# Contiguous scores, grouped products, a split GpSimd share, and row sums reordered through DRAM, in a graph convolution with attention

## The chip, the cores and the metric

The kernel runs on one core of one Trainium2 chip. A core has TensorE (PE, matmuls), VectorE (DVE), ScalarE (ACT), GpSimd (POOL) and SyncE (SP), which here issues most transfers; all work on their own queues and meet at semaphores. The metric is the device time of one execution in microseconds: three runs gave 1207.43, 1208.03 and 1208.35, median 1208.03.

## The reference

```python
x = _layernorm(x + relu(adj @ x @ W0.T + b0))          # layer 0, x is 4096 x 256, adj 4096 x 4096
q, k, v = x @ Wq.T + bq, x @ Wk.T + bk, x @ Wv.T + bv   # layer 1
a = q @ k.T / sqrt(256) + adj + adj
x = _layernorm(x + softmax(a, axis=-1) @ v)
```

All is float32. adj is dense for the kernel: 4096 x 4096 numbers, 64 MB, read once for each layer.

## The kernel before, in words

Each matmul operand is kept as a rounded high part (HI) and the rest (LO), and a product is formed from HI*HI, HI*LO and LO*HI. Rows are worked on in 32 tiles of 128.

**First layer.** `y = x @ W0.T` is made and kept as `rhs_split`. Then for each tile 4 chunks of adj are loaded (`a_raw`), split by ScalarE (HI) and VectorE (LO), and multiplied (`aggregate`, L460 to L478): for each of the 32 blocks one matmul of 512 columns (adj HI against y HI and LO side by side) and one of 256 (adj LO against y HI). They stand in groups of two and two. VectorE adds bias and residual and takes the row statistics, GpSimd runs three Newton steps for the reciprocal root and scales the rows (`normalise`).

**Between the layers** x is transposed to `x1T_split`, z (the folded query-key product) and v are projected.

**Second layer.** For each tile t four chunks c of 1024 scores are made (`score`, L549): z tile against `x1T_split`, three passes over two halves of the features, two PSUM banks of 512 per chunk, 48 matmuls per tile. The moving operand is read in 16 runs of 32 columns (a `rearrange` with the quadrant `a` outside `w`), so that the scores stand in PSUM in the order that the later transpose wants. VectorE adds adj and takes the maximum in one instruction of 1024 columns (`add_adj`, L931), then the maximum over the row (`whole_max`, its last instruction L951). ScalarE takes the exponential (L746), with row sums per chunk in `row_sum_of`. The rows of the scores stand in an order other than that of the output ("score order" and "tile order"), because the transposition of P is done in two parts: SyncE deals the probabilities, in four transfers a chunk (`deal`, L358), to other partitions in `dealt`, and VectorE transposes blocks of 32 x 32 (`transpose_p`, L953). ScalarE rounds the result in two halves (L753), GpSimd (L1174) and VectorE (L806) each take the LO part of one half (`pT_lo`), and TensorE multiplies with v (`attend`, L572): for each of 32 blocks 512 columns with HI and 256 with LO, alternating. The row sums must change from score order to tile order too: TensorE does it with a matmul by a permutation (`move_sums`, L565 to L570), VectorE sums and inverts them (`invert_sum`, L969).

The order is written out by hand for each engine, one tile a step. TensorE (`step`, L595) goes: scores 0 of tile t+1, product 2 of tile t-1, scores 1, product 3, `move_sums(t)`, scores 2, product 0 of t, scores 3, product 1. VectorE (L995) goes: LO of chunk 3 of t-1, add 0 of t+1, transpose 0 of t, LO 0, add 1, transpose 1, residual and statistics of t-1, LO 1, add 2, transpose 2, LO 2, add 3, maximum of t+1, `invert_sum(t)`, transpose 3. SyncE's queue (`feed`, L367) is in order as well: deal 0, z tile, residual, deal 1, adj, deal 2, adj, deal 3, two of adj; each waits for what it needs and holds up what is behind it. GpSimd takes its halves of chunks 0 to 2, then the whole `finish` of the tile before (Newton steps, scaling, store of out), then its half of chunk 3.

## Time and profile before

| engine | busy us | share of span | instructions |
|---|---|---|---|
| PE matmul | 1172.8 | 97% | 6266 |
| PE weight load | 999.5 | 83% | 6266 |
| DVE | 810.7 | 67% | 1384 |
| ACT | 496.5 | 41% | 741 |
| POOL | 600.5 | 50% | 1086 |

The profiled execution took 1209.78 us, its span from first to last instruction is 1208.1 us; the mean granted TensorE clock was 0.992 of full speed. The DMA engines' packets took 75.2% of 16 engines' span on the main queue. Busy shares are means over stages with different limits: the first layer ends near 400 us, the second begins near 450 us. The modelled ends of matmuls overlap, so that a TensorE that is busy all the time can still be held back a little.

### The profile page before, as it was taken

Reading aid. Unit: us, or ns where it says so; the run is one execution under the profiler, and the core shown is the slowest. Engines: PE = TensorE matmul, PEld = TensorE weight load, DVE = VectorE, ACT = ScalarE, POOL = GpSimd, SP = SyncE. Lnnn points to the kernel's source line nnn. Section 1 sums busy time; section 2 is a strip of 40 time slices with the busy share of each in tenths; the row PEclk is TensorE's granted clock in tenths of the full one; section 3 lists DMA queues with packets and bytes.
Section 4 is the critical chain, followed back from the end, with each engine's and each line's share of the span. In section 5 each row is a group of like instructions: output and inputs, shape, how many; then the busy total and the mean of one; then the engine's idle time right before and its main releaser. Section 6 shows DMA issues by size and latency. Waiting matters only on the chain.

```text
span 1208.1 us, 22226 instructions
## 1 busy us (share of the span) xinstructions
PE 1172.8 (97%) x6266; PEld 999.5 (83%) x6266; DVE 810.7 (67%) x1384; ACT 496.5 (41%) x741; POOL 600.5 (50%) x1086
## 2 busy tenths in 40 slices
PE   7999999999999998999999999999999999999985
PEld 7888888888888876888888888888888888888864
DVE  6766556656655885767667767767767767767764
ACT  6533433433332762443443343343343343343341
POOL 0277777777778520343444444444444444443443
PEclk9999999999999999999999999999999999999997
DMA  8666676676664688799899899789898789888872
GB/s 263 217 218 222 231 226 216 222 234 213 223 231 150 174 236 213 199 215 208 189 210 213 192 216 206 200 219 205 201 214 217 194 213 211 200 211 210 205 168 50
DMA packets 153000, 249.33 MB, mean 206 GB/s; under 512 B 16560, under 2 KB 111536, under 8 KB 152976
## 3 DMA queue, kind: packets, MB, share of 16 engines
q1 hardware_dynamic: 148416, 236.58, 75.2%
q0 software_dynamic: 4560, 12.46, 3.2%
q8 instruction: 12, 0.20, 0.1%
q14 instruction: 12, 0.10, 0.0%
HBM read 160.89 MB, written 20.97 MB: 151 GB/s over the span
## 4 chain that ended last, share of the span: by engine, by line
PE 55%; DVE 1%; issue 1%; POOL 1%; DMA 0%; ACT 0%; SPq 0%; ACTq 0%; DVEq 0%; POOLq 0%
PE o_bank L581 18%; PE o_bank L583 9%; PE s_pair L410 9%; PE s_pair L412 9%; PE s_pair L411 9%; DVE pT_split L806 0%; DMA dealt<-scores 0%; POOL pT_split L1174 0%; PE t_bank L569 0%; ACT pT_split L753 0%; DVE pT L958 0%; DVE scores L936 0%; SPq L364 0%; POOL normed L1119 0%; DVE pT_last L958 0%
## 5 line engine op out<-in xcount | busy, mean ns | idle before, releaser
L581 PE MATMUL o_bank<-rhs_split,pT_split 128*128 128x512 f32 x1024 | 366.4, 396 | 10.7 <-DVE pT_split L806 6.4
L1174 POOL TENSOR_TENSOR pT_split<-pT,pT_split 128x512 fp32r<-128x512 f32 x126 | 163.2, 1295 | 375.9 <-ACT pT_split L753 375.1
L473 PE MATMUL o_bank<-rhs_split,a_split 128*128 128x512 f32 x1024 | 321.7, 395 | 0.0
L583 PE MATMUL o_bank<-rhs_split,pT_split 128*128 128x256 f32 x1024 | 288.4, 282 | 0.0
L753 ACT ACTIVATE pT_split<-pT 128x512 fp32r<-128x512 f32 x252 | 145.4, 624 | 328.0 <-DVE pT L958 323.7
L581 PEld LDWEIGHTS o_bank<-rhs_split,pT_split 128*128 128x128 f32 x1024 | 193.5, 189 | 58.8 <-POOL pT_split L1174 12.7
L476 PEld LDWEIGHTS o_bank<-rhs_split,a_split 128*128 128x128 f32 x1024 | 192.4, 188 | 45.5
L679 ACT ACTIVATE a_split<-a_raw 128x1024 fp32r<-128x1024 f32 x128 | 135.5, 1061 | 207.8 <-DMA a_raw<-in_adjT 161.9
L806 DVE TENSOR_TENSOR pT_split<-pT,pT_split 128x512 fp32r<-128x512 f32 x126 | 128.8, 1022 | 118.9 <-ACT pT_split L753 118.9
L410 PE MATMUL s_pair<-x1T_split,z_tile 128*128 128x512 f32 x512 | 206.8, 404 | 1.7 <-DVE row_max_of L936 1.0
L958 DVE STREAM_TRANSPOSE pT<-dealt 128x1024 f32<-128x1024 f32 x126 | 156.5, 1242 | 74.3 <-DMA dealt<-scores 69.4
L412 PE MATMUL s_pair<-x1T_split,z_tile 128*128 128x512 f32 x512 | 204.2, 399 | 0.0
L411 PE MATMUL s_pair<-x1T_split,z_tile 128*128 128x512 f32 x512 | 203.9, 398 | 0.0
L476 PE MATMUL o_bank<-rhs_split,a_split 128*128 128x256 f32 x1024 | 201.2, 278 | 0.0
L583 PEld LDWEIGHTS o_bank<-rhs_split,pT_split 128*128 128x128 f32 x1024 | 195.3, 191 | 5.0
L746 ACT ACTIVATE scores<-scores,exp_bias 128x1024 f32<-128x1024 f32 x128 | 145.8, 1141 | 110.4 <-DVE exp_bias L951 110.4
L936 DVE CUSTOM_DVE_ANT_0 scores<-s_pair,adj_ring 128x1024 f32<-128x1024 f32 x128 | 155.5, 1215 | 10.9 <-DMA adj_ring<-in_adj 7.7
L473 PEld LDWEIGHTS o_bank<-rhs_split,a_split 128*128 128x128 f32 x1024 | 155.9, 189 | 0.0
L806 DVE TENSOR_TENSOR a_split<-a_raw,a_split 128x1024 fp32r<-128x1024 f32 x128 | 148.5, 1220 | 1.5 <-ACT a_split L679 1.4
L410 PEld LDWEIGHTS s_pair<-x1T_split,z_tile 128*128 128x128 f32 x512 | 96.2, 188 | 24.7 <-DVE row_max_of L936 1.3
L412 PEld LDWEIGHTS s_pair<-x1T_split,z_tile 128*128 128x128 f32 x512 | 96.2, 188 | 24.6
L411 PEld LDWEIGHTS s_pair<-x1T_split,z_tile 128*128 128x128 f32 x512 | 96.5, 189 | 18.9
(111 smaller groups left out, 1081.2 us busy)
## 6 DMA issues: line engine op xcount, KB each, us to landing
a_raw<-in_adjT SPq DMA_DIRECT2D x128, 512.0 KB, 6.0
adj_ring<-in_adj SPq DMA_DIRECT2D x128, 512.0 KB, 5.3
dealt<-scores SPq DMA_DIRECT2D x512, 128.0 KB, 4.1
z_scratch<-z_stage SPq DMA_DIRECT2D x32, 256.0 KB, 3.2
z_tile<-z_scratch SPq DMA_DIRECT2D x32, 256.0 KB, 4.1
x_raw<-in_xT SPq DMA_DIRECT2D x8, 512.0 KB, 4.3
resid<-in_x SPq DMA_DIRECT2D x32, 128.0 KB, 2.3
x_scratch<-normed POOLq DMA_DIRECT2D x32, 128.0 KB, 2.3
```

The source lines that it names most:

```text
L410: pe.matmul(bank, left(HI), right(HI), start=first, stop=False)
L411: pe.matmul(bank, left(HI), right(LO), start=False, stop=False)
L412: return pe.matmul(bank, left(LO), right(HI), start=False, stop=last)
L473: pe.matmul(o_bank[slot][:, :], a_split[:, slot, c, HI, cols], rhs_split[:, jt, :, :], start=(jt == 0), stop=False)
L476: done = pe.matmul(o_bank[slot][:, D:2 * D], a_split[:, slot, c, LO, cols], rhs_split[:, jt, HI, :], start=False, stop=(jt == TILES - 1))
L581: pe.matmul(o_bank[slot][:, :], pT_split[:, piece % 4, HI, k, :], rhs_split[:, jt, :, :], start=(jt == 0), stop=False)
L583: done = pe.matmul(o_bank[slot][:, D:2 * D], pT_split[:, piece % 4, LO, k, :], rhs_split[:, jt, HI, :], start=False, stop=(jt == TILES - 1))
L746: act.activation(s, s, ACT.Exp, bias=exp_bias[:, slot, :], scale=2.0, accum_out=row_sum_of[:, slot, c:c + 1]).then_inc(p_ready, 1)
L806: return dve.tensor_tensor(out, whole, hi.bitcast(F32), ALU.subtract)
L936: dve.tensor_tensor_reduce(out=scores[:, slot, c * SCW:(c + 1) * SCW], in0=s_pair[c % 2].rearrange("p b n -> p (b n)"), in1=adj_ring[:, c ...
L958: dve.transpose(turned[:, :, :].rearrange("p w (q i) -> p q w i", q=QUADS), dealt[:, c % DR].rearrange("p q (w i) -> p q w i", i=S)).then_ ...
L1174: pool.tensor_tensor(pT_split[:, PP * c % 4, LO], turned[:, 0:GT], pT_split[:, PP * c % 4, HI].bitcast(F32), ALU.subtract).then_inc(pT_lo_ ...
```

## The change

Five things, in one diff. (1) `score` reads its moving operand contiguously and writes PSUM in 16 runs of 32 columns instead; adj comes in a matching order from the host, and scores are counted per bank (`SB` = 8 a tile) instead of per chunk. (2) `add_adj` works bank by bank, two instructions of 512 columns in place of one of 1024. (3) Products are grouped: in the first layer eight of 512 columns and then eight of 256, in the second four and four, and in the second layer the group of 256 alone waits for the LO part. (4) GpSimd's `normalise` is split in `newton` and `scale_rows`; the Newton steps stand ahead of its half of chunk 2, scaling and store behind it. (5) The matmul of the sums is gone; SyncE stores the sums of a tile to DRAM behind deal 3 and loads them in the other row order behind deal 0 of the next tile, and VectorE inverts them just ahead of the residual.

```diff
-                need(pe, s_ready, SC * t + c - 1)
                 for b in range(2):
+                    need(pe, s_ready, SB * t + 2 * c + b - 3)
                     for h in range(HALVES):
-                        done = three_passes(s_bank[2 * (c % 2) + b],
+                        done = three_passes(s_bank[2 * (c % 2) + b].rearrange("p (a w j) -> p w a j", a=QUADS, j=S),
                                             lambda part: z_tile[:, slot, part, h, :],
-                                            lambda part: x1T_split[:, h, part, :].rearrange(
-                                                "p (c w a j) -> p c a w j", c=SC, w=WC, a=QUADS, j=S
-                                            )[:, c, b * QUADS // 2:(b + 1) * QUADS // 2, :, :],
+                                            lambda part: x1T_split[:, h, part, c * SCW + b * BANK:
+                                                                   c * SCW + (b + 1) * BANK]
+                                            .rearrange("p (w a j) -> p w a j", a=QUADS, j=S),
                                             h == 0, h == HALVES - 1)
-                done.then_inc(s_product, 1)
+                    done.then_inc(s_product, 1)
...
-                chunk_ready(pe, t, c)
                 for piece in range(PP * c, PP * (c + 1)):
+                    need(pe, pT_hi, HC * t + piece + 1)
                     for k in range(GT):
-                        jt = piece * GT + k
-                        pe.matmul(o_bank[slot][:, :], pT_split[:, piece % 4, HI, k, :], rhs_split[:, jt, :, :],
-                                  start=(jt == 0), stop=False)
+                        pe.matmul(o_bank[slot][:, :], pT_split[:, piece % 4, HI, k, :],
+                                  rhs_split[:, piece * GT + k, :, :], start=(piece == 0 and k == 0), stop=False)
+                    need(pe, pT_lo_dve if piece % PP else pT_lo_pool, SC * t + c + 1)
+                    for k in range(GT):
                         done = pe.matmul(o_bank[slot][:, D:2 * D], pT_split[:, piece % 4, LO, k, :],
...
-                move_sums(t, slot)
...
+            def store_sums(t, slot):
+                sp.dma_start(sums_dram[t], row_sum_of[:, slot]).then_inc(sum_stored[slot], 16)
+
+            def load_sums(i, slot):
+
+                sp.wait_ge(sum_stored[slot], 16 * (i + 1))
+                sp.dma_start(sums_moved[:, slot], sums_dram[2 * i + slot].rearrange("(i q) c -> q i c", q=QUADS)
+                             ).then_inc(sum_loaded[slot], 16)
...
-                hold(dve, "vector", s_product, SC * t + c + 1)
-                dve.tensor_tensor_reduce(out=scores[:, slot, c * SCW:(c + 1) * SCW],
-                                         in0=s_pair[c % 2].rearrange("p b n -> p (b n)"),
-                                         in1=adj_ring[:, c % AR, :],
+                for b in range(2):
+                    hold(dve, "vector", s_product, SB * t + 2 * c + b + 1)
+                    dve.tensor_tensor_reduce(out=scores[:, slot, c * SCW:(c + 1) * SCW]
+                                             .rearrange("p (a n) -> p a n", a=QUADS)[:, :, b * P:(b + 1) * P],
+                                             in0=s_bank[2 * (c % 2) + b].rearrange("p (a n) -> p a n", a=QUADS),
...
-                dve.wait_ge(sum_moved, t + 1)
-                dve.tensor_reduce(row_sum[:, :], t_bank[slot][:, 0:SC], AX_X, ALU.add).then_inc(sum_found, 1)
+                dve.wait_ge(sum_loaded[slot], 16 * (i + 1))
+                dve.tensor_reduce(row_sum[:, :], sums_moved[:, slot, :], AX_X, ALU.add).then_inc(sum_found, 1)
...
+            def turn(t, i, slot, again):
+                pT_lo(t, 0)
+                pT_lo(t, 1)
+                newton(TILES + 2 * i + slot, slot)
+                pT_lo(t, 2)
+                finish(i, slot, again)
+                pT_lo(t, 3)
```

What stands on VectorE in the loop of the second layer, from the second addition of adj to the residual: names read out<-in, and `ISA scores,row_max_of` is the addition with its maximum. Before:

```order
L936 ISA scores,row_max_of<-s_pair,adj_ring 128x1024
L936 ISA row_max_of 128x1
L247 ISA
L958 STREAM_TRANSPOSE pT<-dealt 128x4x8x32
L978 ISA
L979 REGISTER_ALU
L980 REGISTER_ALU
L981 REGISTER_ALU
L982 SCALAR_TENSOR_TENSOR acc<-o_bank,inv_sum,resid 128x256
```

Now, at the same place:

```order
L938 ISA scores,row_max_of<-s_pair,adj_ring 128x4x128
L938 ISA row_max_of 128x1
L244 REGISTER_ALU
L938 ISA scores,row_max_of<-s_pair,adj_ring 128x4x128
L938 ISA row_max_of 128x1
L249 REGISTER_ALU
L962 STREAM_TRANSPOSE pT<-dealt 128x4x8x32
L975 REGISTER_ALU
L976 TENSOR_REDUCE row_sum<-sums_moved 128x1
L978 RECIPROCAL inv_sum<-row_sum 128x1
L984 REGISTER_ALU
L987 SCALAR_TENSOR_TENSOR acc<-o_bank,inv_sum,resid 128x256
```

The addition is two instructions with a read of the accumulator each, and the reduce and the reciprocal have moved here from behind the row's maximum.

On SyncE, from deal 0 of a tile to deal 1, before:

```order
L364 DMA dealt<-scores 32x4x256 x4
L372 ISA
L373 ISA
L373 DMA z_tile<-z_scratch 128x512
L375 REGISTER_ALU
L376 ISA
L376 DMA resid<-x_bv_scratch 128x256
L242 REGISTER_ALU
L364 DMA dealt<-scores 32x4x256 x4
```

And now:

```order
L365 DMA dealt<-scores 32x4x256 x4
L373 REGISTER_ALU
L374 ISA
L374 DMA sums_moved<-sums_scratch 128x1x4
L384 ISA
L385 ISA
L385 DMA z_tile<-z_scratch 128x512
L387 REGISTER_ALU
L388 ISA
L388 DMA resid<-x_bv_scratch 128x256
L244 REGISTER_ALU
L365 DMA dealt<-scores 32x4x256 x4
```

The load of the sums stands ahead of the z tile, the residual and deal 1.

## Rows read from the trace of the kernel before

**Rows 1.** Tile views, early second layer: count, duration min/median/max ns, first and last start us

```profile
L951 DVE TENSOR_TENSOR exp_bias<-c_all,row_max x9: 159/160/161, 509.2 to 693.5; 128x1 f32<-128x1 f32 x9
...
L569 PE MATMUL t_bank<-row_sum_of,to_tile x16: 168/210/253, 521.2 to 679.8; 128*128 128x4 f32 x16
```

**Rows 2.** The same tile views over the rest of the second layer

```profile
L951 DVE TENSOR_TENSOR exp_bias<-c_all,row_max x19: 159/159/161, 716.4 to 1125.2; 128x1 f32<-128x1 f32 x19
...
L569 PE MATMUL t_bank<-row_sum_of,to_tile x36: 167/210/253, 725.3 to 1111.4; 128*128 128x4 f32 x36
```

**Rows 3.** Timeline, VectorE, one turn: start us, us, engine, line, form [idle <-releaser]

```profile
716.38 0.16 DVE L951 TENSOR_TENSOR exp_bias<-c_all,row_max 128x1 f32<-128x1 f32 x1
716.46 0.15 DVE L971 TENSOR_REDUCE row_sum<-t_bank 128x1 f32<-128x4 f32 x1
...
716.85 1.25 DVE L958 STREAM_TRANSPOSE pT<-dealt 128x1024 f32<-128x1024 f32 x1
...
723.19 1.25 DVE L958 STREAM_TRANSPOSE pT<-dealt 128x1024 f32<-128x1024 f32 x1 [1.97 <-DMA dealt<-scores]
...
728.16 1.23 DVE L958 STREAM_TRANSPOSE pT<-dealt 128x1024 f32<-128x1024 f32 x1
...
731.59 0.69 DVE L806 TENSOR_TENSOR pT_split<-pT,pT_split 128x512 fp32r<-128x512 f32 x1
732.20 1.22 DVE L936 CUSTOM_DVE_ANT_0 scores<-s_pair,adj_ring 128x1024 f32<-128x1024 f32 x1
733.34 0.08 DVE L936 DVE_READ_ACCUMULATOR2_ANT row_max_of<- 128x1 f32 x1
...
738.90 0.16 DVE L951 TENSOR_TENSOR exp_bias<-c_all,row_max 128x1 f32<-128x1 f32 x1
```

**Rows 4.** Timeline, TensorE, around the matmul of the row sums

```profile
702.30 0.28 PE L583 MATMUL o_bank<-rhs_split,pT_split 128*128 128x256 f32 x1
...
702.88 0.40 PE L411 MATMUL s_pair<-x1T_split,z_tile 128*128 128x512 f32 x1
...
705.24 0.40 PE L412 MATMUL s_pair<-x1T_split,z_tile 128*128 128x512 f32 x1
```

**Rows 5.** Timeline, TensorE, projections of v (256) and z (512)

```profile
441.64 0.28 PE L412 MATMUL s_pair<-w_split,x1T_split 128*128 128x256 f32 x1
...
444.15 0.28 PE L412 MATMUL s_pair<-w_split,x1T_split 128*128 128x256 f32 x1
...
445.38 0.39 PE L412 MATMUL o_bank<-x1T_split,w_split 128*128 128x512 f32 x1
...
447.43 0.39 PE L412 MATMUL o_bank<-x1T_split,w_split 128*128 128x512 f32 x1
```

**Rows 6.** Timeline, TensorE, first layer's products

```profile
199.63 0.63 PE L473 MATMUL o_bank<-rhs_split,a_split 128*128 128x512 f32 x2
...
205.21 0.63 PE L473 MATMUL o_bank<-rhs_split,a_split 128*128 128x512 f32 x2
```

**Rows 7.** Timeline of SyncE's issues (start us, us), and tile view of dealt

```profile
721.22 0.34 SPq L376 DMA_DIRECT2D resid<-x_bv_scratch  x1
721.75 2.49 SPq L364 DMA_DIRECT2D dealt<-scores  x4
...
DMA to landing us min/median/max: 3.3/4.6/5.6
```

**Rows 8.** Timeline, GpSimd, last share of a tile

```profile
720.96 1.30 POOL L1174 TENSOR_TENSOR pT_split<-pT,pT_split 128x512 fp32r<-128x512 f32 x1
```

**Rows 9.** Timeline, VectorE, end of the program

```profile
1191.01 1.37 DVE L806 TENSOR_TENSOR pT_split<-pT_last,pT_split 128x512 fp32r<-128x512 f32 x1 [0.97 <-ACT pT_split L753]
1195.78 0.48 DVE L982 SCALAR_TENSOR_TENSOR acc<-o_bank,inv_sum,resid 128x256 f32<-128x256 f32 x1 [3.40 <-PE o_bank L583]
```

**Rows 10.** Source and tile views of ScalarE's reads of PSUM

```profile
L711 ACT ACTIVATE z_raw<-s_pair,bz_col x14: 1172/1184/1197, 395.4 to 441.1; 128x512 f32<-128x512 f32 x14
...
L701 ACT ACTIVATE x1T_split<-t_bank x16: 578/588/599, 387.8 to 443.3; 128x512 fp32r<-128x512 f32 x8, 128x512 f32 x8
```

More of the change, by code:

```diff
@@ L65, with two_layers @@
 AX_X = mybir.AxisListType.X
-def two_layers(nc, xT, x, adjT, adj, w0T, wq, wk, wvT, b0, bq, bk, bv, eye, to_tile_in,
-               to_score_in, out):
+def two_layers(nc, xT, x, adjT, adj, w0T, wq, wk, wvT, b0, bq, bk, bv, eye, to_score_in, out):
     z_dram = nc.dram_tensor("z_scratch", (TILES, P, 2, HALVES, P), F32, kind="Internal").ap()
     x1_dram = nc.dram_tensor("x1_scratch", (TILES, P, D), F32, kind="Internal").ap()
+    sums_dram = nc.dram_tensor("sums_scratch", (TILES, P, SC), F32, kind="Internal").ap()
     x1b_dram = nc.dram_tensor("x1_bv_scratch", (TILES, P, D), F32, kind="Internal").ap()
@@ L219, in two_layers @@
         pv_done = sem("pv_done")
-        sum_moved = sem("sum_moved")
+        sum_stored = [sem(f"sum_stored{i}") for i in range(2)]
+        sum_loaded = [sem(f"sum_loaded{i}") for i in range(2)]
         sum_found = sem("sum_found")
@@ L370, in feed @@
                 deal(t, slot, 0)
+                if not first:
+                    load_sums(i - 1 + slot, 1 - slot)
                 if ahead >= 2:
-                    sp.wait_ge(s_product, SC * (t + 1))
+                    sp.wait_ge(s_product, SB * (t + 1))
                     sp.dma_start(z_tile[:, slot].bitcast(F32), z_dram[t + 2]).then_inc(z_loaded[slot], 16)
@@ L466, in aggregate @@
                     pe.wait_ge(a_ready, AC * t + c + 1)
-                    for j in range(0, JA, 2):
-                        for part in (HI, LO):
-                            for jj in (j, j + 1):
-                                jt = c * JA + jj
-                                cols = slice(jj * P, (jj + 1) * P)
-                                if part == HI:
-                                    pe.matmul(o_bank[slot][:, :], a_split[:, slot, c, HI, cols],
-                                              rhs_split[:, jt, :, :], start=(jt == 0), stop=False)
-                                else:
-                                    done = pe.matmul(o_bank[slot][:, D:2 * D], a_split[:, slot, c, LO, cols],
-                                                     rhs_split[:, jt, HI, :], start=False, stop=(jt == TILES - 1))
+                    for j in range(JA):
+                        pe.matmul(o_bank[slot][:, :], a_split[:, slot, c, HI, j * P:(j + 1) * P],
+                                  rhs_split[:, c * JA + j, :, :], start=(c == 0 and j == 0), stop=False)
+                    for j in range(JA):
+                        done = pe.matmul(o_bank[slot][:, D:2 * D], a_split[:, slot, c, LO, j * P:(j + 1) * P],
+                                         rhs_split[:, c * JA + j, HI, :], start=False,
+                                         stop=(c == AC - 1 and j == JA - 1))
                     done.then_inc(a_used, 1)
@@ L1006, in step @@
                     add_adj(*ahead, 2)
+                invert_sum(*behind)
                 residual(*behind)
@@ L1175, in pT_lo @@
                                    pT_split[:, PP * c % 4, HI].bitcast(F32), ALU.subtract).then_inc(pT_lo_pool, 1)
-            def pieces(t):
-                for c in range(SC - 1):
-                    pT_lo(t, c)
-            pieces(0)
-            pT_lo(0, 3)
-            pieces(1)
-            finish(0, 0, False)
-            pT_lo(1, 3)
-            pieces(2)
-            finish(0, 1, False)
-            pT_lo(2, 3)
-            pieces(3)
-            finish(1, 0, True)
-            pT_lo(3, 3)
-            with pool.Fori(2, TILES // 2 - 1) as i:
-                pieces(2 * i)
-                finish(i - 1, 1, True)
-                pT_lo(2 * i, 3)
-                pieces(2 * i + 1)
-                finish(i, 0, True)
-                pT_lo(2 * i + 1, 3)
-            pieces(TILES - 2)
-            finish(TILES // 2 - 2, 1, True)
-            pT_lo(TILES - 2, 3)
+            def turn(t, i, slot, again):
[5 more added lines that the diff above has]
+                pT_lo(t, 3)
+            for c in range(SC):
+                pT_lo(0, c)
+            turn(1, 0, 0, False)
+            turn(2, 0, 1, False)
+            turn(3, 1, 0, True)
+            with pool.Fori(2, TILES // 2 - 1) as i:
+                turn(2 * i, i - 1, 1, True)
+                turn(2 * i + 1, i, 0, True)
+            turn(TILES - 2, TILES // 2 - 2, 1, True)
             for c in range(SC):
                 pT_lo(TILES - 1, c, pT_last[c % 2])
+            newton(2 * TILES - 2, 0)
             finish(TILES // 2 - 1, 0, True)
@@ L1219, in score_order, with bank_order @@
         return a.reshape(TILES, QUADS, S, -1).transpose(0, 2, 1, 3).reshape(a.shape)
+    def bank_order(a):
+        return a.reshape(-1, SC, QUADS, 2, WC // 2, S).transpose(0, 1, 3, 2, 4, 5).reshape(a.shape)
     x, adj = tile_order(x), tile_order(adj)
@@ L1240 @@
             adj_tiled.reshape(TILES, P, AC, JA, P).transpose(0, 4, 2, 3, 1)).reshape(TILES, P, AC, ACW),
[L1241 removed]
+        "adj": np.ascontiguousarray(bank_order(score_order(adj))).reshape(TILES, P, N),
         "w0T": features_first(L0_gnn_W),
```

59 lines of the change are left out of this document (28 added, 31 removed).

## The prediction, made before the change was run

> **What bounds the kernel now.** Read first the table of busy shares: TensorE is busy 97% of the span, everything else at most 67%, which suggests that only TensorE's work counts. The period of a row tile tells another story. In the second layer each tile has one pair of the sums' matmuls (L569). Over eight tiles early in the stage (16 records, two per tile) their starts go from 521.2 to 679.8, seven periods, so 22.66 us; that is TensorE alone, with no wait. VectorE's last instruction of a tile's maximum (L951) comes at 509.2 to 693.5 over nine tiles, eight periods, 23.04 us [rows 1]. So VectorE's cycle is longer than TensorE's and TensorE's head start melts, tile by tile. In the rest of the stage both have the same period: 18 periods in 408.8 us, 22.71 us, for VectorE, and 17 in 386.1 us, 22.71 us, for TensorE [rows 2]. TensorE shows as full there because the modelled ends of matmuls overlap, but it is being held to VectorE's pace. Two loops of nearly the same length stand side by side.
>
> VectorE's loop is read from one turn of its timeline [rows 3]. From the bias of tile t+1 (716.38) to its first transpose (723.19) 6.81 us pass, and the wait in that row names the transfer dealt<-scores: this is exponential, four deal transfers, landing, and VectorE has 1.97 us to spare. From there to the next bias (738.90) 15.71 us pass, in which VectorE either works or waits for ScalarE's rounding of what it has just transposed. Nothing in this turn waits for TensorE. So whatever is put on VectorE between its first transpose and the bias lengthens the loop one for one, and what TensorE saves does not shorten it.
>
> **TensorE's part of the change.** The sums' matmul goes: from the last product before it (702.30) to the second matmul after it (702.88) 0.58 us pass [rows 4]; without it this is one 256-column step (0.1195, below) and one 512-column step (0.236), so 0.22 us goes per tile, 7 us in all 32. The scores now read contiguous columns: today's strided 512-column matmul comes every 0.236 us (702.88 to 705.24, ten steps) [rows 4]; the same three passes over contiguous columns in the projection of z come every 0.228 us (445.38 to 447.43, nine steps) [rows 5]. 48 of them per tile give 0.39 us, 12.6 us in all. What the permuted write to PSUM costs no row shows; the near row is the read side, 0.008 us for the same sixteen runs of 32, so between a gain of 0.39 us and nothing per tile if it only moves to the other side. I take the gain. TensorE's own step would be 22.66 - 0.22 - 0.39 = 22.05 us. The whole 20 us would count only if VectorE kept up.
>
> Grouping the products by half: in the first layer a pair of products takes 5.58 us / 16 = 0.349 us in groups of two and two (199.63 to 205.21) [rows 6]. Long runs of one kind come every 0.228 us (512) and 0.1195 us (256; 441.64 to 444.15, 21 steps) [rows 5], together 0.347 us. 1024 pairs at 0.0015 us give -1.5 us; the other end is the same the other way. I take -1. In the second layer it changes no pace that counts, but LO products wait for less, which matters only in the tail.
>
> **VectorE's part.** The addition of adj is split in two of 512 columns. Today 1024 columns take 1.14 us from start to next start (732.20 to 733.34), and a 512-column instruction 0.61 us (731.59 to 732.20) [rows 3]: two are 1.22 us, +0.08 us. If the halves did not overlap with their accumulator reads at all it could be 1.54 us, +0.40; below nothing it can't go, since the columns are the same. I take 0.08, since these are the same pipeline's rows. Three of the four additions lie in the loop's tight part: +0.24 us. The fourth lies in the slack of 1.97 us and is free.
>
> The inversion of the sums (reduce and reciprocal) takes 0.39 us (716.46 to 716.85) [rows 3]. Before, it stands right behind the bias, in the slack before the first transpose: free. Now it stands behind the second transpose, ahead of the residual, in the tight part: +0.39 us, full price. Its data are no matter: the sums' load is issued behind deal 0, some 9 us earlier.
>
> SyncE gets two more transfers per tile. The store stands behind deal 3, where it is ahead of nothing urgent. The load stands between deal 0 and the z tile, so everything to deal 1 moves by one issue, 0.53 us (721.22 to 721.75). The last of deal 1's four parts is issued at about 723.6 (721.75 + 2.49 less a quarter of it) and lands 3.3 to 5.6 us later, median 4.6 [rows 7], so near 728.2; the transpose that needs it starts at 728.16 without a wait [rows 3], so it had landed by then. With +0.53 it lands by 728.7, against a need at 728.24, moved by one split addition. So a wait of 0 to 0.5 us, and up to 1.1 if the small packets cost a second issue's worth; I take 0.10. Queued behind it are the residual, the rest of the tile and, by the bias, the next exponential.
>
> GpSimd: its share of the last chunk today starts at 720.96, straight behind the store of out [rows 8], and TensorE's fourth chunk comes as it ends. With Newton steps moved ahead of the third chunk, that last share can start some 2 us sooner. That gives TensorE slack which it doesn't need, and the first transpose waits for the deals, later than GpSimd ends. The store of out is issued earlier too: part one of the loop could get shorter or longer by some 0.3 us, for which no row speaks either way; I take 0.
>
> **Sum.** Per loop +0.24 +0.39 +0.10 = +0.73 us, 22.71 to 23.44, and TensorE at 22.05 idles 1.4 us of it. 30 loops: +21.9. The first tile's four additions: +0.3. First layer: -1. Tail: today the last half of the last chunk ends at 1192.38 (1191.01 + 1.37) and the residual starts at 1195.78, after 8 pairs of products, 2.8 us [rows 9]; now only four 256-column products, 0.5 us, are left behind that half: -2.3; the sums' load ahead of the second last deals puts back 0.6. Together +19.5 on the profiled execution's 1209.8, so 1229.3; the median of the runs is 1.8 lower, which gives 1227.5, say 1228.
>
> **Rivals.** (a) The deals land sooner. The store of out leaves the time in which deal 0 is under way, so part one shrinks. For it: that part swings, and both loops are near. Against: the same bytes then run just ahead of deal 0. It decides from the point where deal 0 lands 0.65 us earlier (19.5 / 30); with 1.4 us or more TensorE is the bound and the time is 1228 - 30 x 1.39 = 1186. Faster case: 1186 to 1205.
> (b) The gains of landing and the price of VectorE cancel: 1208.
> (c) The sums' 16-byte pieces hold up deal 1 by the full 1.1 us, or the halves of an addition don't overlap (3 x 0.32 us). Either adds 1.0 us to the loop: 1228 + 30 = 1258. For it: deal 1 has next to no margin; against: only 2 KB are moved.
> (d) Writing PSUM in runs slows the matmul. ScalarE's reading of PSUM in such runs takes 1184 ns, and 588 ns for as many contiguous ones [rows 10]. If TensorE's write doubled likewise, from 0.228 to 0.456 us, its step would be 22.05 + 48 x 0.228 = 33.0 us, 1208 + 30 x 10.3 = 1517. It decides from (23.44 - 22.05) / 48 = 0.029 us per matmul, so from 0.257 us on. Against: the strided read costs only 0.008 us now.
> By the Trainium skill, "PSUM — Partial Sum Buffer", Specifications (TRN2), any non-contiguous access pattern there slows matmuls significantly. No row here has a matmul that writes so, and the read side's 0.008 us is not significant; if the rule held at full weight, (d) would be the case.
>
> **Chances.** Forecast 0.62, its own range 1216 to 1242 (0.3 us per loop either way and the ends). (a) 0.13, (b) 0.07, (c) 0.14, (d) 0.04. A change under 0.2% can't be told from none. Faster 0.13, same 0.07, slower 0.80. The range 1207 to 1252 leaves out most of (a), the far end of (c), and (d).
>
> **What would show it.** Right: the bias's period near 23.4 us, TensorE's starts with gaps of some 1.4 us per tile, reduce and reciprocal in the place between second transpose and residual at 0.39 us, the two halves of an addition in 1.2 us, no wait for TensorE on VectorE. Wrong: a period of 22.1 us (then TensorE is the bound and rival a holds), a wait for dealt before the second transpose of over 0.5 us (c), or scores matmuls every 0.26 us or more (d).

## The result and the profile after

The changed kernel takes 1236.25 us (median of five runs, 1235.57 to 1236.58); the kernel before, measured beside it, took 1207.43 us (five runs, 1205.58 to 1208.35). The ratio is 1.024, with a 95% interval of 1.0226 to 1.0254: slower by 28.8 us. 1228 had been forecast, 1207 to 1252 as the range. The profiled execution took 1236.58 us with a span of 1234.9 us, against 1208.1 before.

The engine table of the changed kernel, busy us with share of the span and instructions:

```profile
PE 1182.5 (96%) x6202; PEld 987.0 (80%) x6202; DVE 848.9 (69%) x1640; ACT 496.1 (40%) x741; POOL 605.0 (49%) x1086
```

TensorE has 64 matmuls fewer and looks almost as full as before, VectorE has 256 instructions and 38 us more. As before, the shares do not tell what bounds the kernel; the period of a tile does. Tile view of the last instruction of a row's maximum over the same stretch of the second layer, count, duration, first and last start, of the kernel before:

```profile
L951 DVE TENSOR_TENSOR exp_bias<-c_all,row_max x28: 159/159/161, 509.2 to 1125.2; 128x1 f32<-128x1 f32 x28
```

and of the changed kernel:

```profile
L955 DVE TENSOR_TENSOR exp_bias<-c_all,row_max x27: 159/160/161, 510.9 to 1127.0; 128x1 f32<-128x1 f32 x27
```

27 periods in 616.0 us are 22.81 us, 26 in 616.1 us are 23.70: +0.88 us a tile. One turn of VectorE in the changed kernel, which answers to [rows 3] (timeline: start, us, engine, line, operation, form, idle time before it and its releaser):

```profile
724.36 0.16 DVE L955 TENSOR_TENSOR exp_bias<-c_all,row_max 128x1 f32<-128x1 f32 x1
724.56 1.25 DVE L962 STREAM_TRANSPOSE pT<-dealt 128x1024 f32<-128x1024 f32 x1
...
731.49 1.25 DVE L962 STREAM_TRANSPOSE pT<-dealt 128x1024 f32<-128x1024 f32 x1 [1.78 <-DMA dealt<-scores]
...
735.32 0.68 DVE L938 CUSTOM_DVE_ANT_0 scores<-s_pair,adj_ring 128x512 f32<-128x512 f32 x1
735.93 0.08 DVE L938 DVE_READ_ACCUMULATOR2_ANT row_max_of<- 128x1 f32 x1
735.93 0.68 DVE L938 CUSTOM_DVE_ANT_0 scores<-s_pair,adj_ring 128x512 f32<-128x512 f32 x1
736.54 0.08 DVE L938 DVE_READ_ACCUMULATOR2_ANT row_max_of<- 128x1 f32 x1
736.54 1.23 DVE L962 STREAM_TRANSPOSE pT<-dealt 128x1024 f32<-128x1024 f32 x1
737.70 0.11 DVE L976 TENSOR_REDUCE row_sum<-sums_moved 128x1 f32<-128x4 f32 x1
737.85 0.16 DVE L978 RECIPROCAL inv_sum<-row_sum 128x1 f32<-128x1 f32 x1
738.25 0.48 DVE L987 SCALAR_TENSOR_TENSOR acc<-o_bank,inv_sum,resid 128x256 f32<-128x256 f32 x1 [0.24 <-DVE inv_sum L978]
...
740.53 0.68 DVE L807 TENSOR_TENSOR pT_split<-pT,pT_split 128x512 fp32r<-128x512 f32 x1
...
744.89 1.49 DVE L807 TENSOR_TENSOR pT_split<-pT,pT_split 128x512 fp32r<-128x512 f32 x1 [1.30 <-ACT pT_split L754]
...
748.13 0.16 DVE L955 TENSOR_TENSOR exp_bias<-c_all,row_max 128x1 f32<-128x1 f32 x1
```

The loop has the same shape, and the reader can see each addition to it. The split addition takes 1.22 us in two starts 0.61 apart (735.32 to 736.54). Behind the second transpose (736.54) the residual starts 1.71 us later (738.25), with the reduce, the reciprocal and 0.24 us of waiting for the reciprocal's result between them. Nothing waits for TensorE.

Means of the turn's stretches over tiles 2 to 29, worked out from the same timeline in both traces:

| stretch on VectorE | before | after | change |
|---|---|---|---|
| end of bias to transpose 0 (exponential, deal, landing) | 6.93 | 6.61 | -0.32 |
| transpose 0 to transpose 1 | 4.98 | 5.25 | +0.27 |
| transpose 1 to residual | 1.16 | 1.74 | +0.58 |
| residual to LO 1 | 2.27 | 2.30 | +0.03 |
| LO 1 to transpose 2 | 1.75 | 1.85 | +0.10 |
| transpose 2 to end of LO 2 | 3.91 | 4.02 | +0.11 |
| end of LO 2 to end of next bias | 1.82 | 1.91 | +0.09 |
| sum | 22.82 | 23.68 | +0.86 |

Of the whole span's +26.8 us, the bias of tile 1 comes 0.6 us earlier (481.4 against 482.0), the 30 turns from there to the bias of tile 31 (1195.4 against 1169.3) bring 26.7, of which the first alone (bias of tile 1 to that of tile 2, 29.5 us against 27.2) brings 2.3, and the tail from that bias to the end, 38.9 us before and 39.5 now, brings 0.6.

TensorE in the changed kernel, start and us as before: the last scores of a chunk, and the product behind them:

```profile
755.82 0.39 PE L424 MATMUL s_pair<-x1T_split,z_tile 128*128 128x512 f32 x1
756.05 0.39 PE L425 MATMUL s_pair<-x1T_split,z_tile 128*128 128x512 f32 x1
756.27 0.39 PE L426 MATMUL s_pair<-x1T_split,z_tile 128*128 128x512 f32 x1
756.61 0.74 PE L583 MATMUL o_bank<-rhs_split,pT_split 128*128 128x512 f32 x2
```

The scores come every 0.2305 us on the mean (0.2365 before, [rows 4]), so the write to PSUM in runs costs next to nothing, and in this turn the product starts 0.34 us after the matmul before it, where 0.23 is the step when nothing waits. The waits of TensorE in the same stretch (engine, line, what it waited for: us in total, times, longest):

```profile
PE o_bank L583 <- ACT pT_split L754: 8.3, 19, 0.7
PE o_bank L587 <- POOL pT_split L1182: 1.9, 11, 0.2
```

That is 0.4 us a tile, less than is really lost. Over the 28 turns of the table, 3.02 us pass on the mean from the first product of a chunk to the next scores, and 2.88 from there to the next product; where nothing waits (a later kernel, below) these are 2.78 and 2.77. Four times the difference is 1.4 us a tile.

### The profile page after: what moved, and what is told of

Its sections match the earlier page's. It is cut to its first block and busy times, and to the rows that moved or that the text cites. A ratio compares the mean times of both kernels' runs of the same rounds, so it can differ in the third digit from the quotient of the medians.

```text
span 1234.9 us, 23020 instructions
## 1 busy us (share of the span) xinstructions
PE 1182.5 (96%) x6202; PEld 987.0 (80%) x6202; DVE 848.9 (69%) x1640; ACT 496.1 (40%) x741; POOL 605.0 (49%) x1086
## 5 line engine op out<-in xcount | busy, mean ns | idle before, releaser
L583 PE MATMUL o_bank<-rhs_split,pT_split 128*128 128x512 f32 x1024 | 282.2, 397 | 15.1 <-ACT pT_split L754 14.8
L482 PE MATMUL o_bank<-rhs_split,a_split 128*128 128x512 f32 x1024 | 256.6, 392 | 0.0
L807 DVE TENSOR_TENSOR pT_split<-pT,pT_split 128x512 fp32r<-128x512 f32 x126 | 153.2, 1216 | 118.8 <-ACT pT_split L754 118.8
L583 PEld LDWEIGHTS o_bank<-rhs_split,pT_split 128*128 128x128 f32 x1024 | 182.1, 190 | 56.6 <-ACT pT_split L754 14.6
L482 PEld LDWEIGHTS o_bank<-rhs_split,a_split 128*128 128x128 f32 x1024 | 184.1, 189 | 32.9
L424 PE MATMUL s_pair<-x1T_split,z_tile 128*128 128x512 f32 x512 | 201.1, 393 | 2.9 <-DVE row_max_of L938 2.9
L425 PE MATMUL s_pair<-x1T_split,z_tile 128*128 128x512 f32 x512 | 201.1, 393 | 0.0
L426 PE MATMUL s_pair<-x1T_split,z_tile 128*128 128x512 f32 x512 | 200.9, 392 | 0.0
L587 PEld LDWEIGHTS o_bank<-rhs_split,pT_split 128*128 128x128 f32 x1024 | 151.1, 190 | 58.1 <-POOL pT_split L1182 40.5
L587 PE MATMUL o_bank<-rhs_split,pT_split 128*128 128x256 f32 x1024 | 171.9, 290 | 10.1 <-POOL pT_split L1182 4.6
L938 DVE CUSTOM_DVE_ANT_0 scores<-s_pair,adj_ring 128x512 f32<-128x512 f32 x256 | 165.3, 681 | 10.2 <-PE s_pair L426 4.9
L485 PEld LDWEIGHTS o_bank<-rhs_split,a_split 128*128 128x128 f32 x1024 | 139.7, 190 | 10.0
L485 PE MATMUL o_bank<-rhs_split,a_split 128*128 128x256 f32 x1024 | 142.8, 282 | 0.0
L426 PEld LDWEIGHTS s_pair<-x1T_split,z_tile 128*128 128x128 f32 x512 | 96.1, 188 | 21.1
```

Source lines behind the costliest of these rows:

```text
L424: pe.matmul(bank, left(HI), right(HI), start=first, stop=False)
L425: pe.matmul(bank, left(HI), right(LO), start=False, stop=False)
L426: return pe.matmul(bank, left(LO), right(HI), start=False, stop=last)
L482: pe.matmul(o_bank[slot][:, :], a_split[:, slot, c, HI, j * P:(j + 1) * P], rhs_split[:, c * JA + j, :, :], start=(c == 0 and j == 0), sto ...
L485: done = pe.matmul(o_bank[slot][:, D:2 * D], a_split[:, slot, c, LO, j * P:(j + 1) * P], rhs_split[:, c * JA + j, HI, :], start=False, sto ...
L583: pe.matmul(o_bank[slot][:, :], pT_split[:, piece % 4, HI, k, :], rhs_split[:, piece * GT + k, :, :], start=(piece == 0 and k == 0), stop= ...
```

## The experiments

Each ratio is to the kernel before on the same chip, and of each the row of the bias in the same view is shown where the period is the verdict. Between the fastest and the slowest run of one kernel there are 1 to 5 us, and the interval of a ratio is some 2 us to either side, so that two kernels whose intervals overlap are told apart only by their traces.

**1. Old scores in the changed kernel.** The strided read, the contiguous write and the single addition of 1024 columns come back; everything else stays as changed.

```diff
-                        done = three_passes(s_bank[2 * (c % 2) + b].rearrange("p (a w j) -> p w a j", a=QUADS, j=S),
+                        done = three_passes(s_bank[2 * (c % 2) + b],
...
-                for b in range(2):
-                    hold(dve, "vector", s_product, SB * t + 2 * c + b + 1)
...
+                hold(dve, "vector", s_product, SB * t + 2 * c + 2)
+                dve.tensor_tensor_reduce(out=scores[:, slot, c * SCW:(c + 1) * SCW],
```

> The changed kernel with the scores and the addition of adj as before (strided moving operand, plain PSUM write, one addition of 1024 columns); all the rest as changed. Theory A, VectorE's loop sets the pace: the matmuls of the scores get slower (0.230 to 0.236 us each), the additions cheaper (two of 0.61 us to one of 1.14, with what hangs on it 0.27 us a loop), so the kernel gets faster in spite of slower matmuls: period of the bias 23.68 to 23.4 us, time 1236 - 8 = 1228. Theory B, TensorE sets the pace: 48 x 0.006 x 31 = 9 us slower, 1245.

1235.03 us, ratio 1.0234 (1.0216 to 1.0251). Both numbers fell. That TensorE's pace counts (theory B) is out: with the slow scores back nothing got slower. But the stretches with the three single additions got shorter by 0.31 us a turn (0.13, 0.10 and 0.08), and this came back as 0.22 us of later landing of deal 0 (6.83 us behind the bias, not 6.61) and 0.09 us on LO 2 (1.57 us, not 1.48): the period stayed at 23.66 against 23.68, and the 1.2 us of the medians lie within the intervals. The split additions show on VectorE's line, but this run gives them no price in time.

**2. Load and inversion of the sums early.** The load is issued ahead of deal 0, and reduce and reciprocal stand ahead of transpose 0, in VectorE's slack.

```diff
-                deal(t, slot, 0)
                 if not first:
                     load_sums(i - 1 + slot, 1 - slot)
+                deal(t, slot, 0)
...
                 add_adj(*ahead, 0)
+                invert_sum(*behind)
                 transpose_p(t, 0)
...
-                invert_sum(*behind)
                 residual(*behind)
```

> The changed kernel with the sums' load ahead of deal 0 instead of behind it, and their reduce and reciprocal ahead of the first transpose, in VectorE's idle time there. Theory A: 0.58 us (reduce, reciprocal and the wait for it) and 0.19 us (wait for deal 1) leave the loop, 23.68 to 22.9 us, 30 loops: 1236 - 23 = 1213. Rival: the loop grew by its transfers, which stay as many, so 1230 or more; or the load ahead of deal 0 holds deal 0 up by one issue of 0.5 us, which gives back 15 us: 1228.

1219.10 us, ratio 1.0104 (1.0087 to 1.0121). The direction holds, a quarter of the way is missing; the profiled execution was the fastest of the four, 1214.88. Its bias, 23.07 us a tile:

```profile
L955 DVE TENSOR_TENSOR exp_bias<-c_all,row_max x27: 158/159/160, 509.1 to 1108.8; 128x1 f32<-128x1 f32 x27
```

and its place behind transpose 1:

```profile
727.98 1.23 DVE L962 STREAM_TRANSPOSE pT<-dealt 128x1024 f32<-128x1024 f32 x1
729.14 0.43 DVE L987 SCALAR_TENSOR_TENSOR acc<-o_bank,inv_sum,resid 128x256 f32<-128x256 f32 x1
```

The residual follows the transpose by 1.16 us, as before the change, and no transpose 1 waits for its deal. Again 0.2 us came back ahead of transpose 0.

**3. The load alone early.** To part the two edits of experiment 2, the inversion stays in its tight place.

> The changed kernel with one issue moved: the load of the reordered sums stands ahead of deal 0's issues, not behind them. The reciprocal and the residual's division stay where the change put them. Theory A (of the two parts of the earlier run that moved both, the inversion's place was worth nearly all): the wait of 0.19 us for deal 1 goes, deal 0 lands 0.2 us later, as it did there, and the loop stays at 23.65 us: 1236 us, between 1230 and 1237. Rival (the place of the load was what cost): the loop falls to 23.05 us and the time to 1219 us.

1233.32 us, ratio 1.0219 (1.0202 to 1.0236). Theory A holds, the rival falls. Its waits of VectorE in the loop:

```profile
DVE pT L962 <- DMA dealt<-scores: 39.0, 26, 1.9
DVE acc L987 <- DVE inv_sum L978: 6.8, 26, 0.3
```

The 26 waits for dealt are deal 0's, one a tile. In the changed kernel this line has 41.7 us in 38 times: there deal 1 is late as well, now and then. The place of the load was worth 2.9 us (1236.25 to 1233.32; the intervals just overlap, and the mean turn goes from 23.68 to 23.55), that of the inversion, with the load already early, 14.2 (1233.32 to 1219.10).

**4. GpSimd's order alone, in the kernel before.** Newton steps ahead of GpSimd's half of chunk 2, scaling and store behind it. `turn` does LO 0, LO 1, the Newton steps, LO 2, scaling and store, LO 3.

```diff
-                pieces(2 * i)
-                finish(i - 1, 1, True)
-                pT_lo(2 * i, 3)
+                turn(2 * i, i - 1, 1, True)
```

> The kernel before with GpSimd's new order alone (Newton steps ahead of its half of chunk 2, scaling and the store of out behind it). Question: is it the earlier store of out that lets deal 0 land 0.3 us sooner in the changed kernel, and is it the Newton steps that lengthen LO 2 by 0.11 us? Theory A, yes to both: VectorE's loop 22.82 - 0.3 + 0.1 = 22.6 us, below TensorE's 22.66, so TensorE's pace from the start: 1207 - 2 = 1205. Rival, the landing of deal 0 has another cause: 22.9 us, 1207 + 3 = 1210.

1211.48 us, ratio 1.0048 (1.0032 to 1.0064), so slower by some 5.8 us: the rival, not theory A. VectorE's LO parts in one turn of this kernel, chunk 3 of one tile and chunks 0, 1 and 2 of the next:

```profile
717.53 1.38 DVE L806 TENSOR_TENSOR pT_split<-pT,pT_split 128x512 fp32r<-128x512 f32 x1 [1.30 <-ACT pT_split L753]
723.87 1.36 DVE L806 TENSOR_TENSOR pT_split<-pT,pT_split 128x512 fp32r<-128x512 f32 x1 [1.30 <-ACT pT_split L753]
729.72 0.69 DVE L806 TENSOR_TENSOR pT_split<-pT,pT_split 128x512 fp32r<-128x512 f32 x1
734.13 1.46 DVE L806 TENSOR_TENSOR pT_split<-pT,pT_split 128x512 fp32r<-128x512 f32 x1 [1.30 <-ACT pT_split L753]
```

and GpSimd beside the last of them:

```profile
733.60 0.19 POOL L1114 TENSOR_TENSOR rstd<-rstd,newton_a 128x1 f32<-128x1 f32 x1
733.74 1.29 POOL L1177 TENSOR_TENSOR pT_split<-pT,pT_split 128x512 fp32r<-128x512 f32 x1
```

GpSimd's share of chunk 2 no longer starts when its data are there, but when the last Newton step is over. VectorE's LO 2 ends with it: worked out over 28 turns, every LO part of VectorE during which GpSimd's share runs ends 0.55 us behind that share's end, in the kernel before, in the changed one and in this one alike (share to 735.03 here, LO 2 to 735.59). In the kernel before the share starts 0.48 us ahead of LO 2, here 0.27, and LO 2 takes 1.56 us on the mean in place of 1.37. LO 3 has the share beside it for the first time and goes from 0.69 to 1.38 us, in the slack ahead of transpose 0, where it costs nothing. Deal 0 lands 0.12 us sooner. The net is +0.06 us a turn, some 2 us in all. The two profiled executions differ by 1.2 us (spans of 1209.3 and 1208.1), which this covers; the rest of the 5.8, which is what the ratio gives (the medians differ by 4.6, 1211.48 to 1206.89), no view shows.

**5. The old order of GpSimd in the changed kernel**, the reverse of 4.

> The changed kernel with GpSimd's order as before (whole normalisation behind its half of chunk 2). Same question from the other side. Theory A: deal 0 lands 0.3 us later, LO 2 ends 0.11 us sooner: period 23.68 + 0.2 = 23.9, 1236 + 6 = 1242. Rival, the store of out has no part in it: 23.57, 1233.

1234.98 us, ratio 1.0231 (1.0214 to 1.0248): 1.3 us less than the changed kernel, which the intervals don't tell from none, and neither of the two numbers. LO 2 is back at 1.36 us, with the share 0.48 us ahead of it again, and deal 0 lands 0.20 us later, so little of the gain is left. One row shows a price of its own, TensorE's waits in the loop:

```profile
PE o_bank L587 <- POOL pT_split L1183: 29.8, 25, 1.6
```

With GpSimd's last share behind its whole `finish`, TensorE stands 1.2 us a tile for the LO part, and has that much to spare as long as VectorE sets the pace.

**6. VectorE's waits filled, in the changed kernel.** In each turn VectorE waits 1.3 us for ScalarE's rounding, right behind a transpose. Here addition 1 goes ahead of LO 0, and addition 3 and the maximum ahead of LO 2.

```diff
                 transpose_p(t, 0)
+                if not before_last:
+                    add_adj(*ahead, 1)
                 pT_lo(t, 0)
-                add_adj(*ahead, 1)
+                if before_last:
+                    add_adj(*ahead, 1)
...
                 transpose_p(t, 2)
-                if not before_last:
-                    pT_lo(t, 2)
                 add_adj(*ahead, 3)
                 whole_max(t + 1, 1 - slot)
-                if before_last:
-                    pT_lo(t, 2)
+                pT_lo(t, 2)
```

> The changed kernel with nothing but VectorE's order changed in the steady steps: addition 1 between transpose 0 and LO 0, addition 3 and the row's maximum between transpose 2 and LO 2, where VectorE waits for ScalarE for 1.3 us. Theory A: the loop loses over 2.5 us (two additions of 1.2 us go into waits, LO 2 goes behind the maximum) and falls below TensorE's own step of 22.2 us (48 x 0.230 + 32 x 0.348), so TensorE becomes the bound: 30 x (23.68 - 22.2) = 44 us less, 1192, and the contiguous scores pay at last. Rival, the transfers are the bound (deals and adj at 0.89 busy share): 1220 or more.

1191.80 us, ratio 0.9875 (0.9859 to 0.9892): as expected to 0.2 us, and faster than both kernels. Its waits of VectorE in the loop:

```profile
DVE pT L962 <- DMA dealt<-scores: 51.7, 59, 1.8
DVE scores L938 <- PE s_pair L426: 39.4, 69, 1.3
DVE pT_split L807 <- ACT pT_split L754: 36.4, 28, 1.3
```

The wait for ScalarE, 103.8 us in the changed kernel, is down to 36.4, and now VectorE waits for TensorE's scores: the bound has changed sides, at a period of 22.20 us. The addition put ahead also lets VectorE's LO part start when GpSimd's share is over or nearly so: LO 0 goes from 1.36 to 0.81 us on the mean, LO 2 from 1.48 to 0.71 (experiment 4 shows what lengthens them).

**7. The same order in the kernel before.**

> The kernel before with the same new order on VectorE. Theory A: there TensorE's own step of 22.66 us is the bound at once, and today it is held back by only 1.7 us over all tiles, so 1208 - 2 = 1206, somewhere in 1203 to 1207, and period 22.66 for both engines. Rival, VectorE's loop alone was the bound of before: 30 x 2 us less, 1150.

1204.70 us, ratio 0.9984 (0.9974 to 0.9993). Period 22.66 us, the kernel before's own TensorE step of [rows 1]:

```profile
L951 DVE TENSOR_TENSOR exp_bias<-c_all,row_max x28: 158/159/190, 508.9 to 1120.7; 128x1 f32<-128x1 f32 x28
```

The same reorder is worth 44 us in the changed kernel and 2 in the one before (1206.8 beside it). So 12.9 us (1204.70 to 1191.80) is what the change is worth to TensorE once VectorE keeps up. In 11 of this kernel's turns VectorE's LO 3 starts a little ahead of GpSimd's share, and not behind it; one of them on both engines:

```profile
535.35 2.03 DVE L806 TENSOR_TENSOR pT_split<-pT,pT_split 128x512 fp32r<-128x512 f32 x1 [1.30 <-ACT pT_split L753]
535.51 1.31 POOL L1174 TENSOR_TENSOR pT_split<-pT,pT_split 128x512 fp32r<-128x512 f32 x1
```

GpSimd's instruction takes no longer than elsewhere, and VectorE's again ends 0.56 us behind it, so that it takes 2.03 to 2.25 us. This lies in the slack ahead of transpose 0.

**8. Filled, with load and inversion early as well.**

> The changed kernel with both cures: additions in VectorE's waits, and the sums' load and inversion in its idle time. Theory A: with the additions moved TensorE already was the bound (22.2 us), so what took 20 us off alone (the early sums) now takes off nothing of the period: 1192, the same within 2 us. Rival, each cure is worth its own gain: 1192 - 17 = 1175.

1188.89 us, ratio 0.9849 (0.9833 to 0.9865), the fastest of all, and 3 us under what was expected. Of the 3.6 us between the two profiled executions the tail is 0.9 (38.8 us against 39.8 in experiment 6), 1.7 are there by the bias of tile 3, and 0.9 come from turns in which experiment 6 still loses a little. Nearly every period behind the bias of tile 3 is 22.19 us. One quarter of a tile on TensorE, from the first product of a chunk to the first score behind it and on to the next product:

```profile
753.33 1.07 PE L583 MATMUL o_bank<-rhs_split,pT_split 128*128 128x512 f32 x4
...
756.11 0.40 PE L424 MATMUL s_pair<-x1T_split,z_tile 128*128 128x512 f32 x1
...
758.88 1.07 PE L583 MATMUL o_bank<-rhs_split,pT_split 128*128 128x512 f32 x4
```

2.78 and 2.77 us, four of each 22.2: TensorE has no gap left.

**9. The same with the old scores** (the edit of experiment 1).

> As the run before, but with the strided scores and single additions of the kernel before. With TensorE as the bound the same undoing that was worth 1 us when VectorE was the bound must cost: 48 x 0.006 = 0.29 us a tile, period 22.2 + 0.3 = 22.5, 31 tiles: 1192 + 9 = 1201. Rival (the PSUM side costs as much as the SBUF side saved): 1192.

1200.45 us, ratio 0.9947 (0.993 to 0.9964), as expected. The contiguous read, worth nothing in experiment 1, is worth 11.6 us here. The period rises by 0.37 us, from 22.19 to 22.56: 0.28 of it on the scores (2.84 us for twelve, not 2.77) and 0.09 on the products, which the edit does not touch (2.803 us a chunk, not 2.780).

**10. The same as 8 with the products ungrouped** in both layers, as in the kernel before.

> The fastest kernel so far (contiguous scores, sums through DRAM read early, additions and the maximum in VectorE's waits) with the products of the transposed chunks issued and released chunk by chunk as in the kernel before, in place of the groups. Theory: in the loop TensorE is the bound and the products' order is the same work, so the time stays within 2 us of 1189. Rival: the grouping lets TensorE or the engines behind it start later or earlier by 0.1 us or more per loop, so that the time moves by over 3 us either way.

1196.78 us, ratio 0.9911 (0.9894 to 0.9927). The theory of no effect fell: grouping is worth 7.9 us here. One quarter of a tile:

```profile
751.58 0.39 PE L588 MATMUL o_bank<-rhs_split,pT_split 128*128 128x512 f32 x1
...
754.39 0.40 PE L424 MATMUL s_pair<-x1T_split,z_tile 128*128 128x512 f32 x1
...
757.18 0.39 PE L588 MATMUL o_bank<-rhs_split,pT_split 128*128 128x512 f32 x1
```

The eight pairs take 2.81 us in place of 2.78, the scores 2.79 for 2.77: 0.19 us a tile, 5.7 in 30. The first layer gains nothing: from its first product to its last 357.5 us pass ungrouped and 358.4 grouped. The tail, from the bias of tile 31 to the end, is 40.7 us ungrouped and 38.8 grouped. The products behind the last LO part are shorter by 1.6 us (from its end to the residual 3.4 and 1.8), but it is GpSimd that the end hangs on, and its last share starts 1.8 us sooner behind that bias (21.3 us, not 23.1). Why pairs run at 2.81 us a chunk is open: the median per chunk is 2.773 ungrouped with strided scores (experiment 7), 2.803 grouped with strided scores (9), 2.810 ungrouped with contiguous ones (10) and 2.780 grouped with contiguous ones (8). Neither edit alone tells the pace.

## Why the prediction held, step by step

The difference was forecast at +19.5 us between profiled executions and measured at +26.8. The mechanism is the one named; the sum was short by 7.3 us: 3.6 over the 28 turns of the table (0.86 against 0.73), 1.6 in the first turn, which nothing parts further, and 2.4 in the tail, less 0.5 in the last turn. That 0.86 is so near 0.73 is in part luck: five costs on VectorE came out 0.45 us larger than their terms, and deal 0, taken as unchanged, gave 0.32 back.

**VectorE sets the pace; TensorE's savings don't show.** Held. The period rose by 0.86 us (0.73 forecast), nothing on VectorE waits for TensorE, and experiments 1, 7 and 9 show the savings at nothing where VectorE is the bound and at 12 us where it isn't. What is not shown is the whole 28.8 us part by part: undoing the inversion's place gave 14.2, the load's 2.9, the scores with their additions 1.2 and GpSimd's order 1.3, and the grouping was not undone in the changed kernel.

**Split additions +0.24.** Right in size: 0.08 (the stretch's 0.27 less the wait for deal 1), 0.10 and 0.09 us, together 0.27. Undone, they brought no time (experiment 1).

**Inversion +0.39: mis-sized, measured +0.58.** The price had been read in a place where independent work follows the reciprocal [rows 3]. In the new place the residual needs its result at once, and the row shows 0.24 us more of waiting for it. This was the largest missed cost of the loop, some 6 us in 30 turns. Experiments 2 and 3 put a price on the edit of 14.2 us of the 28.8.

**Wait for deal 1 +0.10: mis-sized, measured +0.19.** SyncE's issues in the changed kernel, which answer to [rows 7]:

```profile
728.56 0.64 SPq L374 DMA_DIRECT2D sums_moved<-sums_scratch  x1
729.48 0.34 SPq L385 DMA_DIRECT2D z_tile<-z_scratch  x1
730.01 0.33 SPq L388 DMA_DIRECT2D resid<-x_bv_scratch  x1
730.60 2.52 SPq L365 DMA_DIRECT2D dealt<-scores  x4
```

The load holds the queue for 0.92 us (728.56 to 729.48), not for the 0.53 of a plain issue. That deal 1 was late by less than this is because it lands 3.5 us behind its last issue and not 4.0. The bounds given, 0 to 0.5 and up to 1.1, took it in.

**Deal 0 unchanged: missed, measured -0.32.** Its issues stand where they stood, 1.4 to 3.3 us behind the end of the bias, and the data land sooner, 3.32 us behind the last issue and not 3.64. It had been given at most 0.3 either way. What moves it is open: in experiments 1, 2 and 5 it went back by about 0.2 whatever was undone. In 1 and 5 this was most of what the edit had gained, in 2 a quarter. So a small gain in this loop can vanish in the transfer ahead of transpose 0.

**GpSimd's order at nothing: missed, +0.11 on LO 2.** The Newton steps delay GpSimd's share of chunk 2, from 0.48 us ahead of VectorE's LO 2 to 0.36, and LO 2 ends 0.55 us behind the share, so 1.37 us become 1.48. Experiment 4 shows this growth alone, and 5 takes it away. In the changed kernel's turn above LO 1, with no share beside it, takes 0.68 us (740.53) and LO 2 1.49 (744.89), for the same 512 columns. By the Trainium skill, "SBUF — State Buffer", SBUF: two separate sides, a VectorE instruction with two SBUF inputs and one of GpSimd that reads SBUF lock the same pair of ports, and the later one is blocked until the other ends. The constant 0.55 us behind the share's end agrees. Where VectorE's is the earlier one the trace differs: in the 11 turns of experiment 7 it starts 0.16 to 0.38 us ahead of the share, and still it is the one delayed, while the share keeps its 1.31 us.

**TensorE's step 22.05: measured 22.19** (experiment 8). The sums' matmul went as said. The scores went from 0.2365 to 0.2305 us and not to 0.228, 48 times 0.0025 us or 0.12 us a tile. In the changed kernel TensorE so idles 1.5 us a tile (1.4 forecast).

**Tail -1.7: missed, +0.6.** Two steps of it failed. The first is what is left behind VectorE's last LO part. The sum left four products of 256 columns, but the groups go in order, and the last group of 512 stands behind the group that waits for GpSimd's LO part. The changed kernel, TensorE and then VectorE's residual:

```profile
1219.25 1.09 PE L583 MATMUL o_bank<-rhs_split,pT_split 128*128 128x512 f32 x4
1220.18 0.63 PE L587 MATMUL o_bank<-rhs_split,pT_split 128*128 128x256 f32 x4
```

```profile
1221.02 0.48 DVE L987 SCALAR_TENSOR_TENSOR acc<-o_bank,inv_sum,resid 128x256 f32<-128x256 f32 x1 [1.58 <-PE o_bank L587]
```

The LO part ends at 1219.17, so the residual comes 1.85 us behind it, where it was 3.40 before: 1.55 us gained, not 2.3. The LO part itself ends 0.7 us later behind the last bias (0.6 forecast), which leaves 0.9. The second step is the path. The sum looked at TensorE and VectorE, and the end hangs on GpSimd, which has the Newton steps, the scaling and the store of tile 30 behind its last share. GpSimd in the changed kernel:

```profile
1217.34 1.29 POOL L1182 TENSOR_TENSOR pT_split<-pT_last,pT_split 128x512 fp32r<-128x512 f32 x1 [3.09 <-ACT pT_split L754]
...
1222.75 1.22 POOL L1126 TENSOR_SCALAR normed<-acc,mean_var,rstd 128x256 f32<-128x256 f32 x1 [0.21 <-issue]
1224.58 0.61 POOL L1176 DMA_DIRECT2D out<-normed  x1 [0.61 <-POOL normed L1126]
```

and before:

```profile
1190.53 1.30 POOL L1174 TENSOR_TENSOR pT_split<-pT_last,pT_split 128x512 fp32r<-128x512 f32 x1 [2.69 <-ACT pT_split L753]
...
1197.82 0.62 POOL L1168 DMA_DIRECT2D out<-normed  x1 [0.61 <-POOL normed L1119]
```

The span ends 10.3 us behind the start of this store's issue in both kernels (1234.9 and 1208.1) and in all ten experiments, while from VectorE's last store, on SyncE's queue, to the end it is 7.9 us before and 8.9 now. Behind the last bias GpSimd's share starts 0.7 us later than before (22.0 us, not 21.3), and its store as much. So what the shorter products gain on TensorE and VectorE does not reach the end, and the later start of GpSimd's share does. What delays the share is open. With the load alone early it starts at 22.1 us (experiment 3), with the inversion early too at 21.1 and 21.3 (experiments 2 and 8), but at 21.9 in 9.

**First layer and first tile -0.7.** The number came out, -0.6, and the reason did not. Grouping was to save 1 us in the first layer and costs 0.8: from the first product to the last 357.5 us pass before and 358.4 after, and just so in experiments 10 and 8. The bias of tile 1 comes between 480.6 and 481.7 in kernels that do not differ up to there, so that the -0.6 is no more than scatter.

**Rivals.** (b), cancel, and (d), the slow write to PSUM, fell: 0.2305 us a matmul is far from the 0.257 from which (d) decides. The rule of the Trainium skill, "PSUM — Partial Sum Buffer", Specifications (TRN2), that a non-contiguous pattern slows matmuls significantly, does not show here for sixteen runs of 32 values: the write costs 0.0025 us on 0.228 (0.0045 in experiment 10), and the strided read of the kernel before cost more. The row that (d) was drawn from does not isolate the read of PSUM either: by the program that ScalarE instruction also writes its output with a step of 4 values [rows 10]. (c) was there in part, the wait for deal 1. (a), deals that land sooner, was there too, at half the 0.65 us from which it decides.

## What to carry to other kernels

Before an engine's work is made shorter, the period of each engine's loop is compared: here 12 us of real savings on TensorE were worth nothing, since VectorE's loop set the pace and the edit that carried them lengthened it, and one reorder of VectorE's queue turned the same change from 29 us slower to 15 us faster than the kernel before. A small dependent instruction on a tight path is priced with the wait of the one that needs its result, and a moved one is priced at its new place: slack ahead of the first transpose was free, and the same two instructions 13 us later in the turn cost half the regression. Where an engine stands waiting right behind its own producer, work for the next tile belongs in between. And a gain in the tail counts only on the engine whose chain ends last: here that was GpSimd, which the sum had not followed.

## What the runs showed of the hardware that was not expected

- A matmul of 512 fp32 columns that writes PSUM in 16 runs of 32 comes every 0.2305 us (0.2325 in experiment 10); one that reads its moving operand in such runs every 0.2365; contiguous in both every 0.228 [rows 5].
- A load of 128 pieces of 16 bytes from DRAM holds SyncE's queue for 0.92 us, where plain issues follow each other at 0.53.
- VectorE's subtraction of 512 columns takes 0.68 to 0.69 us alone; with GpSimd's share running when it starts it takes up to 1.65 and ends 0.55 us behind GpSimd's, in all twelve kernels, but for the last 0.14 us of the share, in which the 0.69 it takes alone reach beyond the 0.55 anyway. Where it starts up to 0.38 us ahead of the share (experiment 7) it is delayed too and takes up to 2.25. What delays GpSimd so delays VectorE.
- Reduce, reciprocal and an instruction that needs the result take 0.58 us more than the instruction alone, for data of one to four columns; with independent work behind them the two take 0.39 [rows 3].
- The same products, in the same loop, ran at 2.773 to 2.810 us a chunk, depending on edits elsewhere on TensorE; the cause is open.
- The program's span ended 10.3 us behind the start of the issue of GpSimd's last store in all twelve kernels, although that store landed 2.1 us behind it: in the traces a DRAIN of 7.8 us on GpSimd's queue follows and ends last. SyncE's last store was issued 1.4 to 2.6 us behind GpSimd's and landed over 4 us before the end.
